# Attention products with V: which of two alternating steps uses float32 and which uses 16-bit parts

### Which function is being tuned?

```python
def reference(x, W_attn, W_proj, w_std, w_rec, ffn_weights...):
    xn = layernorm(x)
    fused = xn @ W_attn.T                       # Q_std, K_std, V, Q_low, K_low
    Qf, Kf = ...                                # 16 heads x 4096 x 32, scaled per head; low parts swapped where w_rec > 0.1
    scores = Qf @ Kf.T / sqrt(32)               # per head, causal mask
    out = softmax(scores) @ V                   # per head
    return x + out @ W_proj.T + ffn(xn)         # ffn: gate/up/down with fp8-rounded weights
```

### What was edited?

The parity is turned around: the products of even pairs are now made in 16-bit parts, those of odd pairs in float32. The search batches follow the 16-bit products, so they move from even to odd slots; the three extra slots for the first head's searches move by one. In the first tile of a head, the 16-bit product of the second block now leaves out the start flag, since a product with zeros has opened that bank, as the float32 form did already.

```diff
-in_halves = lambda n: n % 2 == 1
+in_halves = lambda n: n % 2 == 0
...
-OPENING_EXTRA = [21, 37, 53]
+OPENING_EXTRA = [22, 38, 54]
...
-                                                  start=first_pair and part == 0 and at == 0,
+                                                  start=(first_pair and part == 0 and at == 0
+                                                         and not (i == 0 and x == 1)),
                                                   stop=last_pair and part == 1)
```

### What does the profiler show before the change?

One profiled execution on the slowest core, in us unless ns is written; L12 is line 12 of the kernel. 1 busy time (PEld: TensorE's weight loads), 2 busy tenths in 40 slices (PEclk: granted clock), 3 DMA queues, 4 the chain that ended last, 5 costly groups with the idle time before them and its releaser, 6 DMA issues. The chain is left out here.

```text
span 2714.5 us, 47802 instructions
## 1 busy us (share of the span) xinstructions
PE 2553.1 (94%) x19401; PEld 1144.9 (42%) x19424; DVE 1787.7 (66%) x2020; ACT 1498.7 (55%) x2705; POOL 1061.5 (39%) x658
## 2 busy tenths in 40 slices
PE   3899999999997899999999999999999999999788
PEld 1344444444443344444444444444444444434233
DVE  6634434444544777878778778778787787785565
ACT  3522222222222567777777777777777777767343
POOL 0000000000003455556556555565565565556453
PEclk9999999999998999999999999999999999999899
DMA  7310110011014221221212212212212112112554
GB/s 273 110 69 20 49 69 31 34 65 47 19 65 83 69 66 49 67 53 53 73 41 59 80 37 61 72 44 67 55 51 72 49 52 81 37 48 88 172 160 149
DMA packets 168581, 192.57 MB, mean 71 GB/s; under 512 B 93580, under 2 KB 112524, under 8 KB 168364
## 3 DMA queue, kind: packets, MB, share of 16 engines
q1 hardware_dynamic: 164016, 177.84, 22.1%
q10 hardware_dynamic: 4348, 11.69, 1.4%
HBM read 113.67 MB, written 75.43 MB: 70 GB/s over the span
## 5 line engine op out<-in xcount | busy, mean ns | idle before, releaser
L1375 ACT ACTIVATE probs<-scores_out 128x512 f32<-128x512 f32 (+3 forms) x2304 | 1229.2, 560 | 544.9 <-PE scores_out L1131 376.6
L1080 POOL TENSOR_TENSOR probs_low<-probs 128x1024 f16<-128x1024 f32 (+1 forms) x576 | 957.5, 1664 | 776.4 <-ACT probs L1375 776.2
L974 DVE TENSOR_REDUCE row_max<-search 128x2 f32<-128x1024 f32 x840 | 988.7, 1220 | 223.3 <-PE search L942 222.9
L1131 PE MATMUL scores_out<-q_sb,k_sb 97*64 97x512 f16 (+3 forms) x4608 | 809.5, 371 | 71.1 <-ACT probs L1375 46.4
L1160 PE MATMUL scores_out<-probs,v_sb 128*64 128x512 f32 (+1 forms) x2304 | 605.5, 584 | 0.0
L1131 PEld LDWEIGHTS scores_out<-q_sb,k_sb 97*64 97x64 f16 x4608 | 272.3, 108 | 659.4 <-ACT probs L1375 488.7
L1172 PE MATMUL scores_out<-probs,v_parts 128*64 128x512 bf16 (+2 forms) x2304 | 351.9, 360 | 0.0
L340 PE MATMUL gate_up_ps<-xt_part,gate_up 128*128 128x512 f16 x1536 | 341.4, 381 | 3.6 <-ACT gate L438 2.2
L1172 PE MATMUL scores_out<-probs_low,v_parts 128*64 128x512 f16 (+2 forms) x1152 | 230.6, 350 | 0.0
L340 PEld LDWEIGHTS gate_up_ps<-xt_part,gate_up 128*128 128x128 bf16 x1536 | 147.7, 98 | 185.1 <-issue 8.5
L606 DVE SCALAR_TENSOR_TENSOR fuse<-gate_up_ps,up_scale,gate 128x512 f32<-128x512 f32 x96 | 72.1, 751 | 190.7 <-PE gate_up_ps L340 182.8
(11 more groups left out here) (147 smaller groups left out, 1941.5 us busy)
## 6 DMA issues: line engine op xcount, KB each, us to landing
out_scratch<-out_sb SPq DMA_DIRECT2D x120, 256.0 KB
qk_scratch<-qk_part SPq DMA_DIRECT2D x128, 128.0 KB, 2.1
v_scratch<-v_rows SPq DMA_DIRECT2D x32, 512.0 KB, 2.6
v_sb<-v_scratch SPq DMA_DIRECT2D x16, 1024.0 KB, 11.1
attn_part<-qk_scratch SPq DMA_DIRECT2D x30, 512.0 KB
k_sb<-qk_scratch SPq DMA_DIRECT2D x96, 128.0 KB, 2.6
q_sb<-qk_scratch SPq DMA_DIRECT2D x48, 224.0 KB, 3.8
x_sb<-in_x SPq DMA_DIRECT2D x8, 1024.0 KB, 14.7
```

The lines of the kernel that those rows point to most:

```text
L974: ins = nc.vector.reduce_max(row_max[:, lo:lo + 2, j], banks, AX.X)
L1080: nc.gpsimd.tensor_tensor(probs_low[:, buf, 0:width], probs[:, n % NP_BUF, 0:width], probs_high[:, n % NP_BUF, 0:width, 1], ALU.subtract)\
L1131: mm = nc.tensor.matmul(bank[h:h + 2 * D, 0:width], k_sb[s][0:ROWS + 1, j * P + h:j * P + h + 2 * D], q_sb[s][0:ROWS + 1, i * QT + q0:(i + ...
L1375: nc.scalar.activation(probs[:, n % NP_BUF, col:col + width], scores[m % BANKS][:, 0:width], ACT.Exp, scale=EXP_SCALE).then_inc(exp_done, 1)
```

### What were the times without the change?

| what | value |
|---|---|
| median of 3 runs | 2712.04 us (2711.25 to 2717.26) |
| the profiled execution's own time | 2716.32 us |
| its span | 2714.5 us |
| TensorE matmul busy (PE) | 2553.1 us, 94% |
| VectorE busy (DVE) | 1787.7 us, 66% |
| ScalarE busy (ACT) | 1498.7 us, 55% |
| GpSimd busy (POOL) | 1061.5 us, 39% |
| float32 products, L1160, 512 columns | mean 584 ns over all forms, 2304 instructions |
| 16-bit products, L1172 | means 360 and 350 ns, 2304 and 1152 instructions |
| low parts on GpSimd, L1080 | 1.90 us for 1024 columns (448 of them), 0.83 us for 384 (128 of them) |
| reductions of search batches, L974 | mean 1.22 us, 840 of them |

### What was expected?

TensorE was taken to set the pace, waiting for ScalarE through two score banks. Diagonal products were put at 12 us and the shorter wait at 24 us; without a written-out sum, 2688 us was forecast, range 2673 to 2702.

### Did it help?

Change in run time: +0.36%.

The kernel after the change took 2723.60 us (median of 8 runs, 2721.99 to 2728.16), beside 2714.77 us for the kernel before in the same comparison. The ratio is 1.0036, 95% interval 1.0025 to 1.0046: slower by about 9 us, where 24 us or so were forecast as a gain.

What follows compares the result with a forecast made beforehand.

Steps and rivals of the forecast that it cites:

- The sign: Whole kernel: forecast faster at a chance of 0.86, same 0.08, slower 0.06.
- the wait through the score banks: Heads, diagonal slots: TensorE waits for ScalarE's exponentials; 2.84 us falls to 2.63, 0.21 us per tile, 24 us over 112 tiles.
- the copy of a tile: VectorE, slower case: copy right ahead of two 1.22 us reductions makes TensorE wait 0.3 us more per tile, 34 us lost.
- the likeliest case: Whole kernel: 2688 us, with diagonal products put at 12 us and the shorter wait at 24 us.
- the rival: Search banks: VectorE falls behind, 34 us lost against 24 won, 2722 us; chance of slower 0.06.
- three slots of slack: GpSimd: its extra work on wider low parts has three slots of slack; no cost given.
- only changes places: TensorE in the heads: full pairs only change places; the diagonal differs, net 0.09 us per tile, 12 us over 128 tiles.

### Why was the prediction wrong?

**The sign.** A gain of 24 us was forecast (2688 us, 2673 to 2702), and the kernel became slower by 0.36% (2723.60 against 2714.77 us). Two steps failed: one limit in heads 1 to 13, VectorE's reductions, was left out of the sum, and the last head was counted like the others. The reductions took the forecast gain back, and the last head became 7.2 us longer.

**What held.** A slot is the step in which TensorE handles one pair of key blocks; a search is its matmuls for the next head's row maxima, which VectorE reduces. The forecast said that the two slots with a tile's diagonal products are held by the exponentials to 2.84 us, and that with the search between them they would take 2.63 us, 0.21 us less per tile. They took 2.62 us where their rows were read. The reading of the wait through the score banks was right, and so was its size: with VectorE's reductions halved in both kernels the changed one is 1.46 us faster in a middle head, or 0.21 us for each of its seven longer tiles.

**What failed in the middle heads.** VectorE was named as a risk, with the copy of a tile ahead of the reductions as its cause, and its cost was left out of the likeliest case. But VectorE limits the distance of two searches by itself: its two reductions end 0.43 + 2.36 = 2.79 us after a search starts, and only then is the bank free that the next search's second batch needs. The distance was 2.84 us before, so there was at most 0.05 us of room, and the 0.19 us won at one search came back as 0.18 us at the next (2.85 to 3.03). A middle head stayed at 106.3 us. This is shown: with the reductions halved, the stretch behind the diagonal falls back to 2.85 us, and a head takes 104.55 us in the changed kernel against 106.01 in the kernel before with the same cut. In the place that was read, the copy, which the prediction blamed, came too late to be the cause: it began at 1482.56, when the search of 1482.51 had already come too early for the reduction that ended at 1482.65. Whether it would limit next was not tried.

**Luck in the rival.** The prediction's case for a slower kernel, held at a chance of 0.06, gave 2722 us, close to the 2723.60 us measured, but by another sum. It took 34 us lost to VectorE against 24 us won. VectorE did take the gain back, but no more than that, and the loss came from the last head, which that case did not have.

**What failed in the last head.** The forecast counted the last head among those that gain and gave GpSimd's low parts, which the 16-bit products need, "three slots of slack". That is so for TensorE, whose list of waits names GpSimd in neither kernel, but in the last head GpSimd also adds parts for the projection, and VectorE normalises them beside it. The main cause of the slower kernel lies there: the last head, to the start of its last exponential, went from 195.9 to 203.0 us, as much as the whole profiled span (2714.5 to 2721.6 us). With the old parity in the last head alone it takes 193.2 us, and the kernel 2717.84 us, 5.8 of the 8.8 us less (ratio to the kernel before 1.0009, interval 0.9999 to 1.0018). The loss needs GpSimd's low parts: with them left out in the last head the changed kernel and the kernel before take 2706.44 and 2706.93 us. Their length is not it, since with low parts of 128 columns 6.8 us remain between the two (2712.60 and 2705.77 us).

**How the low parts do it.** One place shows it in the rows. After the exponentials of slot 20, VectorE's subtraction took 0.69 us while GpSimd was idle and 1.97 us while a low part ran (2539.21 to 2541.11); the sum behind it took 0.69 us alone and 1.76 us beside an addition (2541.06 to 2542.78). Both ended 0.54 to 0.55 us after GpSimd's operation, and so did all the 28 lengthened two-input operations of VectorE in the last head of the changed kernel and all the 29 in the kernel before (0.55 us). ScalarE then waited 3.77 us for that unit instead of 1.26, with the next exponentials behind it in its queue, and TensorE, which needs those, stood still for 4.45 us instead of 1.97. The Trainium skill says of this, in "SBUF — State Buffer", section "SBUF: two separate sides", that a VectorE operation with two SBUF inputs and a GpSimd operation that reads SBUF take a shared pair of ports as an exclusive lock, so that the later one waits for the whole of the other; by that rule such an operation ends a fixed while after GpSimd's, and the trace agrees, with 0.54 and 0.55 us in these two cases. The reciprocal, with one input, took 3.35 us in both kernels.

**The clock's part.** More than half of the last head's loss is not idle time. TensorE was idle in it for 3.1 us more (34.2 against 31.1 us) and busy for 4.1 us more (168.8 against 164.8 us) with the same 999 matmuls. The granted clock was at the lower of its two levels (1.2 GHz) for 34.1 us instead of 24.1. Matmuls ran in 28.0 and 17.7 us of that; the 10.3 us between them, at half the clock, cost about 5 us (an estimate). From slot 20 on the changed kernel has three lower stretches of 6.8 us, each begun in a pause of 4.0 to 4.8 us in which TensorE waited for exponentials; the kernel before has pauses of at most 3.6 us from there on, and no lower stretch above 3.4 us. The profiled executions of the other kernels line up with this: a longer last head goes with more time at the lower clock.

| kernel | last head, us | TensorE idle, us | at the lower clock, us |
|---|---|---|---|
| before | 195.9 | 31.1 | 24.1 |
| after | 203.0 | 34.2 | 34.1 |
| after, old parity in the last head | 193.2 | 29.1 | 23.9 |
| after and before, low parts of 128 columns | 193.2 and 184.5 | 27.2 and 23.2 | 23.9 and 13.7 |
| after and before, no low parts | 187.0 and 183.5 | 24.8 and 22.7 | 20.5 and 13.7 |
| after and before, additions first | 198.9 and 200.3 | 31.3 and 31.7 | 30.7 and 32.4 |

**What stays open.** That operations collide at slot 20, and that a longer pause and a longer stretch at the lower clock follow there, is seen; how much of the 7 us such collisions make up is argued, not shown. A count of them does not explain it: 28 operations were lengthened after and 29 before, and VectorE's two-input operations in the last head sum to 75.3 us after and 71.4 us before, 3.9 us more. So it matters which of them lie ahead of ScalarE's exponentials. Turning around the order of additions and low parts on GpSimd left the changed kernel at 2721.94 us but brought the kernel before up to 2723.48 us, with as much idle time of TensorE as before and more time at the lower clock. The 195.9 us of the kernel before thus seem to come from a favourable interleaving, which either edit ends; which step of it is worth what was not separated, and no run held the clock.

### What carries over to other kernels?

When a wait is to be removed, ask which limit comes next and how far off it is: here the exponentials held the distance of two searches to 2.84 us and the reductions, on an engine that is busy for 66% of the span, to 2.79 us, so a gain of 0.19 us could not be kept. A parity that "only changes places" also moves work of other engines: look through every stretch in which those engines have a second job, and take its time apart from that of the steady stretches. Where TensorE pauses in such a stretch, split its loss into idle time and longer busy time, and read the granted clock beside it. A comparison with the same cut in both kernels tells more than a cut in the new one alone.

### What did the runs show of the hardware?

On VectorE, operations with two inputs in SBUF took 0.69 us alone and up to 2.38 us beside a GpSimd operation that had begun before them, and the lengthened ones ended 0.55 us after it. GpSimd's operations became longer too: a low part of 1024 columns took 1.90 us in the mean of the kernel before, and 2.32 us where a two-input operation of VectorE had begun 0.12 us ahead of it (at 2544.31 us). The reductions of search banks stayed at 1.22 us, with GpSimd's mean low part at 1.66 us before and 1.85 us after.

TensorE's granted clock was 1.00 in all windows of 200 us from 1000 to 2400 us in both kernels, the higher of its two levels (2.4 GHz), so no part of the difference in the middle heads is the clock's. In the last head it was 0.94 in the mean before and 0.92 after: twelve matmuls of the projection took 2.76 us at 1.00 and 4.54 us where most of them ran at 0.50, after a pause of 4.45 us.
